# One column of the embedding gather moved from GpSimd to single-row DMAs of ScalarE

### What is the reference?

```python
id_feat = item_emb[item_id]                       # item_emb: 91718 x 128
img_feat = gelu(layernorm(item_mm @ mm_w + mm_b))
mask = item_seq == 0                              # item_seq: B x 50
seq_emb = where(mask[..., None], 0.0, item_emb[item_seq])
hist_feat = seq_emb.sum(1) / clip((~mask).sum(1), 1)
x = stack([user, like, view, id_feat, img_feat, hist_feat], axis=1)   # 6 nodes
# graph attention with 4 heads over the 6 nodes, ELU, squeeze-excite gates,
# 15 bilinear pairs, then an MLP 2688 -> 512 -> 256 -> 1 with a sigmoid
```

### What was edited?

In every tile of slot 0 from the third on, GpSimd leaves out the gather of the last history column. VectorE turns that column's 128 IDs, which SyncE loads as one row on one partition, into byte offsets in the table. ScalarE loads them into registers, 32 at a time, and issues one DMA of one row (512 bytes) for each. Two batches of 32 are issued in each tile: one after the gates' exponential, one after `early`. The four batches of a slot-0 tile are so issued during the two tiles ahead of it, and the sum of the last columns waits for them too.

```diff
+BATCH = 32
...
+            def load_col_no(row):
+                sp.dma_start(col_no[0:1, :], ids[bass.ds(row, P), L:L + 1].rearrange("p one -> one p"),
+                             allow_slow_non_contiguous=True).then_inc(col_no_loaded, 16)
...
                     load_ids(row, j)
+                    if j == 0:
+                        load_col_no(row)
...
-                for k in range(FIRST_ROWS, L):
+                for k in range(FIRST_ROWS, L if first or j else L - 1):
                     gather(rows[:, j, k, :], j, 1 + k).then_inc(rows_b_landed[j], 16)
...
+            offset_regs = [act.alloc_register(f"col_off_reg{k}") for k in range(BATCH)]
+            table_bytes = item_emb.bitcast(mybir.dt.uint8).rearrange("v d -> (v d)").unsqueeze(0)
+            col_bytes = rows[:, 0, L - 1, :].bitcast(mybir.dt.uint8)
+
+            def load_col_rows(q):
+
+                act.load(offset_regs, col_off[0:1, q * BATCH:(q + 1) * BATCH])
+                if q == P // BATCH - 1:
+                    act.sem_inc(col_off_taken, 1)
+                offsets = [act.snap(r) for r in offset_regs]
+                for k in range(BATCH):
+                    p = q * BATCH + k
+                    act.dma_start(col_bytes[p:p + 1, :], table_bytes[:, bass.ds(offsets[k], 4 * D)]
+                                  ).then_inc(col_rows_landed[q], 16)
...
                 nc.scalar.activation(se_e[:], se_a[:], ACT.Exp, scale=-1.0).then_inc(se_e_ready, 1)
+                if not last:
+                    act.wait_ge(ids_ready, value(act, SLOTS * (i + 1) + 1))
+                    act.sem_inc(col_rows_begun, 1)
+                    load_col_rows(2 * j)
                 if not last or j + 1 < SLOTS:
                     early(*following(i, j))
+                if not last:
+                    load_col_rows(2 * j + 1)
...
+            def make_col_offsets(i):
+
+                dve.wait_ge(col_no_loaded, value(dve, 16 * i))
+                nc.vector.tensor_scalar(col_pad[:], col_no[:], 0.0, float(ZERO_ROW * 4 * D), ALU.is_equal, ALU.mult
+                                        ).then_inc(col_pad_known, 1)
+                dve.wait_ge(col_pad_known, i)
+                nc.vector.scalar_tensor_tensor(col_off[:], col_no[:], float(4 * D), col_pad[:], ALU.mult, ALU.add)
...
-                dve.wait_ge(rows_b_landed[j], value(dve, 16 * (L - FIRST_ROWS) * (i + 1)))
+                if j:
+                    dve.wait_ge(rows_b_landed[j], value(dve, 16 * (L - FIRST_ROWS) * (i + 1)))
+                else:
+                    dve.wait_ge(rows_b_landed[j], value(dve, 16 * (L - 1 - FIRST_ROWS) * i + 16 * (L - FIRST_ROWS)))
+                    if not first:
+                        landed = value(dve, 16 * BATCH * i)
+                        for q in range(P // BATCH):
+                            dve.wait_ge(col_rows_landed[q], landed)
...
                     dve.wait_ge(v_ready, n)
+                    if j == 0:
+                        if not first:
+                            dve.wait_ge(col_off_taken, i)
+                        make_col_offsets(value(dve, i + 1))
                     make_ids(value(dve, SLOTS * (i + 1) + j + 1), value(dve, 16 * (i + 2)), j)
```

More of the change, by code:

```diff
@@ L82, in build_rec_head @@
         ids_use = sb("ids_use", [P, SLOTS, L + 1], int32)
+        col_no = sb("col_no", [1, P], int32)
+        col_pad = sb("col_pad", [1, P])
+        col_off = sb("col_off", [1, P], int32)
         is_pad = sb("is_pad", [P, SLOTS, L])
@@ L153, in build_rec_head @@
         rows_b_landed = [sem(f"rows_b_landed{j}") for j in range(SLOTS)]
+        col_no_loaded = sem("col_no_loaded")
+        col_pad_known = sem("col_pad_known")
+        col_off_taken = sem("col_off_taken")
+        col_rows_begun = sem("col_rows_begun")
+        col_rows_landed = [sem(f"col_rows_landed{q}") for q in range(P // BATCH)]
         gathers_begun = sem("gathers_begun")
```

### What does the profiler show before the change?

How to read it: one execution, slowest core, us unless ns; L and a number is a source line. 1 busy time by engine, 2 the same in 40 slices (tenths; PEclk the granted TensorE clock), 3 DMA queues, 4 the chain that set the end, 5 groups by cost and what they waited for, 6 DMA issues and landing times.

```text
span 8226.9 us, 48649 instructions
## 1 busy us (share of the span) xinstructions
PE 4678.6 (57%) x14593; PEld 2536.4 (31%) x14593; DVE 4705.8 (57%) x5398; ACT 1713.5 (21%) x2819; POOL 6175.9 (75%) x6535
## 2 busy tenths in 40 slices
PE   3556555555555555655555555555565555555565
PEld 2333333332333233332333233323333233323333
DVE  4555556555555555555655555555655565555555
ACT  1221212121222222121222122222222122212222
POOL 7777777777777777777777777777777777777775
PEclk8777777777777777777777777777777777777777
DMA  3222222222222222222222222222222222222221
GB/s 91 54 54 54 54 54 54 54 55 54 54 54 55 54 54 54 54 54 54 54 54 54 54 54 54 54 54 54 54 54 54 54 54 54 54 54 54 54 54 38
DMA packets 257025, 449.79 MB, mean 55 GB/s; under 512 B 127851, under 2 KB 149494, under 8 KB 257014
## 3 DMA queue, kind: packets, MB, share of 16 engines
q0 software_dynamic: 208896, 428.24, 19.9%
q1 hardware_dynamic: 41232, 13.26, 0.7%
q10 hardware_dynamic: 6886, 8.16, 0.3%
HBM read 449.15 MB, written 0.07 MB: 55 GB/s over the span
## 4 chain that ended last, share of the span: by engine, by line
POOL 74%; issue 25%; PE 0%; DVE 0%; POOLq 0%; ACT 0%; DMA 0%
POOL rows L328 73%; POOL mix L328 1%; PE ps_h L660 0%; DVE ps_gs L559 0%; POOLq L241 0%; DVE mix L552 0%; DMA rows<-in_item_emb,ids_use 0%; POOLq L335 0%; DVE hist_sum L518 0%; PE ps_gs L679 0%; POOLq L334 0%; DMA ids_raw<-in_ids 0%; PE ps_gs L697 0%; ACT L354 0%; POOLq L44 0%
## 5 line engine op out<-in xcount | busy, mean ns | idle before, releaser
L328 POOL DMA_INDIRECT rows<-in_item_emb,ids_use x6400 | 6054.1, 946 | 1950.3 <-issue 1950.3
L660 PE MATMUL ps_h<-w_sb,pairT 128*128 128x512 f32 x3840 | 2030.6, 672 | 7.3
L502 DVE TENSOR_REDUCE rows<-rows 128x128 f32<-128x5376 f32 x128 | 1168.1, 9126 | 1194.9 <-DMA rows<-in_item_emb,ids_use 1194.9
L685 PE MATMUL ps_x<-ident,mix 128*128 128x128 f32 x128 | 60.8, 475 | 2191.2 <-DVE mix L521 2191.2
L660 PE MATMUL ps_h<-w_sb,gT 128*128 128x512 f32 x1536 | 1018.6, 801 | 113.7 <-ACT gT L403 113.7
L660 PEld LDWEIGHTS ps_h<-w_sb,pairT 128*128 128x128 f32 x3840 | 781.1, 218 | 957.2 <-issue 844.0
L559 DVE TENSOR_REDUCE ps_gs<-mix 128x768 f32<-128x4608 f32 x128 | 1027.8, 8030 | 4.4
L685 PEld LDWEIGHTS ps_x<-ident,mix 128*128 128x128 f32 x128 | 23.3, 182 | 2203.0 <-DVE mix L521 2203.0
L697 PE MATMUL ps_gs<-ident,g 128*128 128x128 f32 x768 | 193.3, 423 | 720.5 <-DVE g L570 720.5
L390 ACT COPY xT<-ps_x 128x128 f32<-128x128 f32 x128 | 33.9, 265 | 2420.3 <-PE ps_x L685 2420.3
L552 DVE TENSOR_TENSOR mix<-att,ps_hp 128x3840 f32<-128x3840 f32 x128 | 531.6, 4153 | 4.4
(11 more groups left out here) (108 smaller groups left out, 5143.4 us busy)
## 6 DMA issues: line engine op xcount, KB each, us to landing
rows<-in_item_emb,ids_use POOLq DMA_INDIRECT x6400, 2.5
mm_sb<-in_item_mm SPq DMA_DIRECT2D x128, 64.0 KB
w_sb<-in_mlp_w ACTq DMA_DIRECT2D x1, 5376.0 KB, 26.3
ids_raw<-in_ids SPq DMA_DIRECT2D x128, 25.5 KB
cates_sb<-in_cates SPq DMA_DIRECT2D x128, 11.0 KB
mix<-in_item_emb,ids_use POOLq DMA_INDIRECT x128, 2.5
w_sb<-in_mlp_w ACTq DMA_DIRECT2D x1, 512.0 KB
bi_sb<-in_bi_W ACTq DMA_DIRECT2D x1, 320.0 KB
```

The costliest lines, as they stand in the source:

```text
L328: return nc.gpsimd.indirect_dma_start(out=dst, out_offset=None, in_=item_emb, in_offset=bass.IndirectOffsetOnAxis(ap=ids_use[:, j, column: ...
L502: nc.vector.tensor_reduce(rows[:, j, L, :], rows[:, j, 0:FIRST_ROWS, :].rearrange("p l d -> p d l"), AX.X, ALU.add).then_inc(rows_a_summed, 1)
L660: return nc.tensor.matmul(ps_h1[:], lhsT, w1_sb[:, k, :], start=False, stop=stop)
```

### What were the times without the change?

| what | value |
|---|---|
| median of 3 runs | 8229.12 us (8227.64 to 8230.39) |
| span of the profiled execution | 8226.9 us |
| PE busy | 4678.6 us (57%) |
| DVE busy | 4705.8 us (57%) |
| ACT busy | 1713.5 us (21%) |
| POOL busy | 6175.9 us (75%) |
| DMA, mean rate over the span | 55 GB/s |

### What did the forecast say?

GpSimd's unbroken gathers were taken to bound the kernel: 8229 us less 63 x 1.248 = 79 us gives 8150 us, with ScalarE's batches hidden. Predicted 8152 us, range 8146 to 8900.

### Did it help?

Faster: a run takes 0.92% less time than it did.

The changed kernel takes 8152.5 us (median of 4 runs, 8152.4 to 8154.2), against 8228.4 us before (8227.6 to 8230.4): a ratio of 0.9908 with a 95% interval of 0.9894 to 0.9922, 76 us faster.

A forecast was written before the change was run, and what follows sets the result against it.

The forecast's parts named there:

- Price of a gather: GpSimd's gathers follow without a wait at 1.248 us each; dropping 63, one per later even tile, saves 79 us.
- Are ScalarE's batches hidden?: ScalarE's row batches, at 0.36 to 0.42 us a row, stay hidden under GpSimd's gathers, giving 8150 us.
- The load of 32 registers: On ScalarE, two such loads per tile; no profile row showed their cost, and the sum gave them no time.
- VectorE's two extra operations: On one partition, well under 1 us a tile, where VectorE has slack.
- The budget: ScalarE's cycle, averaged 35.5 us plus two batches, stays under GpSimd's 63 us while a batch is below about 14 us.
- a wait of ScalarE to lie in: First batch in the 11.68 us between se_e and mmT, second in the 19.59 us before the xT copy.
- The other side: Register work makes 0.5 us a row, 17 us a batch; ScalarE's 69.5 us cycle gives about 8950 us; slower 0.46.
- The step that failed: ScalarE's cycle at 17 us a batch: 35.5 + 34 = 69.5 us, 6 us x 126 tiles more.

### Why was the prediction right?

**Outcome and main cause.** The time went from 8228.4 to 8152.5 us (ratio 0.9908, interval 0.9894 to 0.9922); 8152 us was forecast. The cause is the 63 indirect gathers that GpSimd no longer issues. It issues them without a pause, and does so through the whole kernel, so each costs the end its busy time (946 ns) and its gap (0.30 us). With the gathers left out and none of ScalarE's rows issued the kernel took 8154.0 us, the same ratio to before of 0.9908; with all gathers back and the rows issued besides, it took 8234.0 us, no gain.

**Price of a gather.** The forecast took 1.248 us a gather from the distance of two ID gathers, 79 us in all. Measured: 76 us. In the changed kernel's trace the 6337 remaining gathers last 0.4 ns longer each, which is 2.5 us. ScalarE's rows don't explain that: with 36 rows in a batch the mean gather took 945.9 ns, as before the change (946.0 ns). It is of the size by which chips and runs differ.

**Are ScalarE's batches hidden?** This step was the uncertain one, and was given only slightly better odds than its opposite. The forecast had 0.36 to 0.42 us a row, from issues of SyncE (0.33 us) and of ScalarE at the start (0.48 us apart), and so 11.5 to 13.4 us a batch. Measured: 0.319 us a row, 224 ns of it the issue itself, plus a fixed 2.5 us (first batch) or 1.0 us (second) ahead of the first row; 12.8 and 11.2 us a batch. The total was nearly met, its parts were not. The row is cheaper than the issues it was priced from. The load of 32 registers, which the sum left at nothing, takes 2.14 us, and some 0.8 us of register operations follow it. That the two misses nearly cancelled is luck. VectorE's two extra operations, forecast at well under 1 us, took 0.20 and 0.28 us in every second tile.

**The budget.** It was forecast that a batch may take about 14 us, by a cycle of ScalarE of 35.5 us plus two batches against GpSimd's 63 us. With 36 rows in a batch (about 13.2 us on average) the kernel took 8150.6 us, with 40 rows (14.6 us) 8281.8 us; that puts the edge at about 14.1 us. The forecast gave each batch a wait of ScalarE to lie in, and the first batch (12.8 us) was longer than its one, 11.7 us. That didn't matter. The copy behind it came about 1 us late, and most of this was paid by ScalarE's next wait for TensorE, which went from 4.7 to 3.8 us a tile; the rest was paid by VectorE's wait for gathered rows, which went from 9.3 us (9.2 us with none of the rows issued) to 8.9 us, and to 7.6 us with 36 rows.

**The other side.** It was said that at 0.5 us a row, a batch of 17 us, ScalarE would set the cycle and the kernel would take about 8950 us. (The product given, 6 us x 126, added to 8150 us makes 8906 us; with 69.5 - 63 = 6.5 us it makes 8970 us. The stated range ended at 8900 us, below this case, though slower had a chance of 0.46.) The pitch did not come out so. With 48 rows in a batch, which makes batches of 17.1 us on average, the kernel took 9129.4 us. The mechanism was right and its size too small: GpSimd waited 979 us for IDs. The step that failed took the work between the batches as fixed. ScalarE's wait for TensorE behind the first batch rose from 481.8 to 739.6 us over the kernel. In one tile TensorE idled 3.97 us until ScalarE's late copy, its granted clock fell in that stretch from 1.00 to 0.50, and four matmul records took 3.62 us in place of 1.88 us. ScalarE then waited 5.97 us for TensorE. In a tile of the kernel with 40 rows in a batch TensorE idled 2.37 us at this place, the clock was 1.00, the same four records took 1.88 us, and ScalarE waited 3.59 us: so in these tiles the later copy alone did not lengthen the wait, the lower clock did. The Trainium skill, "TensorE: Matmul & The Clock Gate", section "What's actually happening", says that the array's default state is the throttled one and that activity releases it. The trace agrees: the clock fell to 0.50 in the idle stretch, and the changed kernel, with no such stretch, shows 1.00 at the same place.

**Where the DMAs run.** The Trainium skill, "DMA: Bandwidth & Descriptors", section "Issuing engines are not separate DMA queues", says that starting DMAs from several engines saves only the sequencer's time. The trace agrees: the mean DMA rate is 55 GB/s before and after, and all that was gained is GpSimd's issuing time.

### What carries over to other kernels?

Where one engine issues all the time, work moved to an idle engine is worth its issuing time on the first, and the price on the second is a question of its whole cycle, not of the one wait into which the work is put. Add up that engine's cycle with the new work and compare it with the period of the bottleneck; here the distance was about 8 us in 126 us, and 8 rows more in each of four batches (10 us) used it up. Past that edge count more than the work added: an engine that waits in between (here TensorE) can also come back slower.

### What did the runs show of the hardware?

- A DMA of one row (512 bytes) from a register offset costs ScalarE's queue 0.319 us: a move of 29 ns, an issue of 224 ns, and 66 ns of gaps and of the longer first issue of a batch. At the start of the kernel its large constant DMAs were issued 0.48 us apart.
- Loading 32 registers of ScalarE from one partition of the on-chip buffer took 2.14 us (252 loads, 2.11 to 2.16 us). The queue starts such a load while ScalarE still has work: one began at 4039.6 us, and a table load and an activation ran until 4041.5 us. So only 1.0 us of the start of a batch stood alone there, and 2.5 us where less work stood beside the load.

```profile
L377 ACTq TENSOR_LOAD <-col_off x252: 2113/2138/2156, 104.9 to 8015.3; - x126
```

- With 36 rows or more in a batch the queue that the profile calls instruction (q14) moved 2.6 MB in 317 to 319 packets, against 0.10 MB in 12 packets with 32 rows. With 36 rows the kernel took 8150.6 us all the same.
- A row makes two packets. ScalarE's queue (q10) holds 23014 - 6886 = 16128 packets more than before for 8064 rows, and 12.32 - 8.16 = 4.16 MB, 516 bytes a row: the row itself and 4 bytes more.

```profile
q10 hardware_dynamic: 23014, 12.32, 0.5%
```
